# A ViT tower on eight cores: short tile beside tile 1, stacked 64-column transposes, a new order, and loads held to four outstanding

## The diff under test

1. Tiles 0 and 1 stand side by side in the packed load. Tile 0's product uses 128 columns (its 32 and 96 of tile 1), and its bank's further rows are not read.
2. Where a turn has two full tiles and starts with an even one (five of turn2, four of turn3), GpSimd puts the 64-column parts of both tiles beside each other, with two instructions for the odd tile, and one transpose turns both: three for two tiles instead of four. The even tile's part comes out on partitions 0 to 63, the odd tile's on 64 to 127, so ScalarE and VectorE evict n_b with one instruction per tile, and rounded values and rests stand the other way round for odd tiles. Weights of both halves (wq_lo_b, r_split) are then full, and two memsets and one subtraction fall away.
3. The copies of rounded values into n_c are made per turn and tile, not per part.
4. The sync engine waits for an earlier load before it issues certain loads.
5. PLAN and BANKS are new for all engines; one warm-up product falls away.

```diff
-FIRST_WARMS = [1, 1, 1]
+FIRST_WARMS = [1, 1, 0]
...
-    "embed": [0, 1, 2, 3, 4, 5, 7, 8, 10, 16, 20, 24, 28],
-    "turn2": [6, 9, 21, 25, 34, 55, 62],
-    "rows": [11, 12, 13, 18, 19, 26, 31, 32, 38, 41, 45, 48, 66, 67, 74],
-    "values": [14, 22, 35, 44, 54, 57, 61, 73],
-    "scores": [15, 17, 23, 27, 29, 33, 37, 40, 43, 46, 49, 52, 56, 60, 64, 68, 72, 75, 79, 82, 88, 92, 95, 100],
+    "embed": [0, 1, 2, 3, 4, 5, 7, 8, 9, 11, 21, 25, 41],
+    "turn2": [6, 10, 24, 26, 39, 55, 60],
+    "rows": [12, 13, 14, 18, 19, 28, 31, 32, 34, 44, 50, 51, 65, 67, 71],
+    "values": [15, 22, 38, 46, 53, 56, 63, 77],
+    "scores": [16, 20, 23, 27, 30, 33, 37, 40, 42, 45, 49, 52, 57, 62, 66, 70, 74, 78, 82, 86, 90, 93, 99, 102],
+    "router": [17],
...
-    "router": [50],
-    "turn3": [63, 65, 85, 87, 106, 109, 116],
+    "turn3": [59, 64, 80, 85, 109, 111, 114],
...
-    "copy_high": [18, 19, 22, 25],
+    "copy_high": [18, 19, 21, 22, 25, 28, 30],
...
+def stacked(kind, g):
+
+    tiles = TURNS[kind][g]
+    return len(tiles) == 2 and tiles[0] % 2 == 0 and tiles[0] > 0
...
+def copies(g):
+
+    if not stacked(2, g):
+        return [(slice(0, LO), turn_cols(2, g))]
+    return [(slice(LO * n, LO * n + LO), tile_cols(t)) for n, t in enumerate(TURNS[2][g])]
...
         def packed_tile(t, j):
-            start, count = (2 * EMBED, TT) if t else (2 * EMBED + 2 * TT, SHORT)
-            return first_sb[:, j // 2, start + count * (j % 2):start + count * (j % 2 + 1)]
+            start = 2 * EMBED + (SHORT + TT) * (j % 2) + SHORT * t
+            return first_sb[:, j // 2, start:start + TT]
...
             def tile(t):
 
+                if t == 3:
+                    sync.wait_ge(first_in[0], 16)
+                if t == 4:
+                    sync.wait_ge(first_in[2], 16)
+                if t >= 5:
+                    sync.wait_ge(x_in[t - 3], 16)
                 if t - X_RING >= 2:
                     sync.wait_ge(embedded, t + 1 - X_RING)
...
             def small_table(n):
+                sync.wait_ge(first_in[1], 16)
                 sync.dma_start(small_sb[:, :], small).then_inc(small_in, 16)
...
             def attention_weights(n):
+                sync.wait_ge(x_in[3], 16)
                 sync.dma_start(h1_all[:, 0:RAW_Q], raw[:, 0:RAW_Q]).then_inc(raw_q_in, 16)
...
                 first = turn_cols(kind, g).start
+                if stacked(kind, g):
+                    ident = piece("ident", TT)
+                    for n, t in enumerate(TURNS[kind][g]):
+                        pe.wait_ge(pool_xn[kind], t + 1)
+                        pe.transpose(ps[:, TT * n:TT * (n + 1)], slot_of(src, t)[:, 256 * n:256 * n + 128], ident)
+                    pe.transpose(ps[:, 256:256 + TT], slot_of(src, t)[:, 128:256], ident).then_inc(turned[kind], 1)
+                    return
...
                 act.activation(n_hi[:, cols], ps[:, 0:count], ACT.Copy)
-                act.activation(n_b[0:LO, cols], ps[0:LO, 256:256 + count], ACT.Copy).then_inc(act_hi[kind], 1)
+                if stacked(kind, g):
+                    for n, t in enumerate(TURNS[kind][g]):
+                        here = slice(LO * n, LO * n + LO)
+                        last = act.activation(n_b[here, tile_cols(t)], ps[here, 256:256 + TT], ACT.Copy)
+                else:
+                    last = act.activation(n_b[0:LO, cols], ps[0:LO, 256:256 + count], ACT.Copy)
+                last.then_inc(act_hi[kind], 1)
...
+                if stacked(k, g) and t % 2 == 1:
+                    pieces = [(256, slice(0, 128)), (EMBED, slice(128, EMBED))]
+                else:
+                    pieces = [(EMBED * (t % 2), slice(0, EMBED))]
...
             def biased(n):
 
                 t = BIAS_BY_DVE[n]
+                if n >= Y_RING:
+                    dve.wait_ge(dve_z, t - Y_RING + 1)
```

More of the change, by code:

```diff
@@ L46 @@
 WARMS = 6
-FIRST_WARMS = [1, 1, 1]
+FIRST_WARMS = [1, 1, 0]
 BETWEEN_WARMS = [1, 0, 0]
 PLAN = {
-    "embed": [0, 1, 2, 3, 4, 5, 7, 8, 10, 16, 20, 24, 28],
-    "turn2": [6, 9, 21, 25, 34, 55, 62],
-    "rows": [11, 12, 13, 18, 19, 26, 31, 32, 38, 41, 45, 48, 66, 67, 74],
-    "values": [14, 22, 35, 44, 54, 57, 61, 73],
-    "scores": [15, 17, 23, 27, 29, 33, 37, 40, 43, 46, 49, 52, 56, 60, 64, 68, 72, 75, 79, 82, 88, 92, 95, 100],
-    "heads": [30, 42, 47, 59, 71, 83, 94, 104],
-    "project": [36, 39, 51, 53, 58, 69, 76, 77, 89, 97, 99, 107, 108],
-    "router": [50],
-    "turn3": [63, 65, 85, 87, 106, 109, 116],
[L61 to L64, removed]
+    "embed": [0, 1, 2, 3, 4, 5, 7, 8, 9, 11, 21, 25, 41],
[4 more added lines that the diff above has]
+    "router": [17],
+    "heads": [29, 43, 48, 58, 69, 87, 94, 105],
+    "project": [35, 36, 47, 54, 61, 72, 73, 75, 91, 97, 98, 107, 108],
+    "turn3": [59, 64, 80, 85, 109, 111, 114],
+    "logits": [68, 89, 113, 118],
+    "spread": [76, 96, 117, 122],
+    "up": [79, 81, 83, 84, 100, 101, 103, 104, 119, 120, 121, 123, 124, 125, 128, 129],
+    "down": [88, 92, 95, 106, 110, 112, 115, 116, 126, 127, 130, 131, 132],
@@ L65 @@
     "set_zero": [0],
     "set_bias": [1],
[L67 to L99, removed]
[4 rows of a table removed]
@@ L104 @@
-    "rest_q": [10],
-    "rest_p": [15],
+    "stats1": [2, 3, 8, 13, 20, 25, 39, 41, 47, 57, 76, 86, 109],
+    "moments1": [4, 5, 14, 16, 22, 27, 44, 51, 52, 60, 83, 91, 110],
+    "weighted": [6, 7, 18, 19, 29, 32, 48, 54, 59, 64, 93, 103, 119],
+    "embedding": [9, 10, 21, 26, 34, 36, 58, 61, 71, 73, 99, 107, 120],
+    "stats2": [11, 12, 23, 30, 37, 42, 62, 65, 72, 79, 105, 111, 130],
+    "moments2": [15, 17, 28, 33, 38, 49, 69, 70, 84, 90, 115, 116, 132],
+    "biased": [24, 35, 40, 46, 50, 68, 78, 106],
@@ new lines @@
+    "set_scales": [31],
+    "low2": [43, 45, 81, 82, 104, 137, 141],
+    "clip_rows": [53, 55, 56, 66, 75, 85, 92, 94, 98, 122, 131, 144, 165, 171, 176],
+    "clip_values": [63, 97, 113, 126, 138, 143, 170, 193],
+    "clip_scores": [67, 74, 77, 88, 89, 95, 100, 108, 114, 124, 127, 135, 145, 147, 148, 164, 168, 174, 178, 180, 188, 202, 205, 206],
+    "set_router": [80],
+    "clip_heads": [87, 112, 123, 152, 155, 179, 195, 207],
+    "residual": [96, 102, 125, 134, 140, 159, 163, 166, 186, 198, 200, 208, 210],
@@ new lines @@
+    "stats3": [101, 118, 128, 136, 157, 160, 167, 169, 194, 199, 201, 209, 214],
+    "moments3": [117, 121, 129, 139, 158, 161, 172, 173, 197, 203, 204, 213, 215],
+    "set_sel": [133],
+    "low3": [142, 146, 175, 177, 216, 217, 226],
+    "choice": [149, 150, 151, 153, 154, 156, 162, 181, 182, 184, 185, 187, 189, 192, 219, 220, 221, 222, 223, 225, 227, 229, 230, 231, 232, 233, 234, 236],
+    "sum_exp": [183, 212, 237, 238],
+    "finish": [190, 191, 196, 211, 218, 224, 228, 235, 239, 240, 241, 242, 243],
@@ new lines @@
+    "round_q": [0],
+    "high2": [1, 3, 15, 16, 26, 40, 43],
+    "round_p": [2],
+    "rows_evac": [4, 5, 6, 9, 11, 18, 21, 22, 24, 31, 36, 37, 49, 51, 54],
+    "values_evac": [7, 13, 28, 33, 39, 41, 50, 68],
+    "relu": [8, 12, 14, 17, 20, 23, 25, 27, 29, 32, 35, 38, 42, 46, 48, 53, 55, 57, 61, 65, 67, 70, 72, 74],
+    "round_w": [10],
+    "heads_evac": [19, 30, 34, 45, 52, 66, 69, 76],
+    "high3": [44, 47, 59, 64, 79, 80, 81],
+    "spread_evac": [56, 71, 82, 86],
+    "gelu": [58, 60, 62, 63, 73, 75, 77, 78, 83, 84, 85, 87, 88, 89, 90, 91],
[4 rows of a table added]
@@ L106 @@
+    "rest_q": [11],
+    "rest_p": [17],
     "rest_w": [23],
[3 rows of a table removed]
-    "power": [47, 54, 55, 56, 57, 58, 59, 65, 72, 73, 74, 75, 76],
[3 rows of a table added]
+    "power": [45, 54, 55, 56, 57, 58, 65, 67, 72, 73, 74, 75, 76],
     "packed": [0, 1, 2],
@@ L116 @@
     "expert_weights": [15],
-    "copy_high": [18, 19, 22, 25],
-    "store": [20, 21, 23, 24, 26, 27, 28, 29, 30, 31, 32, 33, 34],
+    "copy_high": [18, 19, 21, 22, 25, 28, 30],
+    "store": [20, 23, 24, 26, 27, 29, 31, 32, 33, 34, 35, 36, 37],
     "relu_dve": [],
 }
-BANKS = [0, 1, 2, 3, 0, 1, 2, 3, 0, 1, 3, 2, 0, 1, 2, 0, 3, 2, 0, 1, 3, 2, 3, 0, 1, 2, 3, 0,
[3 rows of a table removed]
+BANKS = [0, 1, 2, 3, 0, 1, 2, 3, 1, 0, 3, 1, 2, 3, 0, 2, 1, 3, 0, 2, 3, 0, 2, 3, 2, 1, 0, 3,
[3 rows of a table added]
 PIECES = [("tok_b", EMBED), ("ln_w", EMBED), ("ln_b", EMBED), ("ident", TT), ("ramp", EXPERTS), ("bound", 6), ("scal", 5), ("b1", FC),
@@ L244, in turn_cols, with groups_of @@
     return slice(tile_cols(tiles[0]).start, tile_cols(tiles[-1]).stop)
+def stacked(kind, g):
+    tiles = TURNS[kind][g]
+    return len(tiles) == 2 and tiles[0] % 2 == 0 and tiles[0] > 0
 def turns_until(kind, col):
     return turn_of(kind, tiles_until(col) - 1) + 1
+def groups_of(p):
+    return sorted({turn_of(2, t) for t in PARTS[p]})
+def copies(g):
+    if not stacked(2, g):
+        return [(slice(0, LO), turn_cols(2, g))]
+    return [(slice(LO * n, LO * n + LO), tile_cols(t)) for n, t in enumerate(TURNS[2][g])]
 def tiles_of(kind, g):
@@ L345, in vit_tower_kernel @@
         h0 = sb("h0", [TT, NT, EMBED], f32)
```

(58 more changed lines are left out.)

## The computation

```python
h = layernorm(patches @ W.T + b) * ln_w + ln_b                 # 768 -> 192
q, k, v = fake_quant(layernorm(h) @ Wqkv.T)                    # 12 heads of 16, -4..3
attn = fake_quant(q @ k.T * 16**-0.5 / 196, 0..7)              # 196 tokens of an image
h = h + fake_quant(attn @ v) @ Wproj.T + bproj
xt = layernorm(h)                                              # mixture of 8 experts
p = softmax((xt @ enc_w + enc_b) @ sw_w + sw_b); e = argmax(p)
h = h + (gelu(xt @ w1[e] + b1[e]) @ w2[e] + b2[e]) * max(p)
```

## Where the time went without the edit

| | |
|---|---|
| median of 3 runs | 132.02 us |
| the profiled execution's own time | 129.29 us |
| spans of its cores | 126.0 to 127.1 us |
| TensorE busy (page) | 120.2 us, 95% |
| VectorE | 85.8 us, 68% |
| ScalarE | 80.5 us, 64% |
| GpSimd | 65.4 us, 52% |
| relu on ScalarE | 24 x 1.566 us |

### One profiled run, no edit

One profiled execution on the slowest core, in us unless ns is written; L12 is line 12 of the kernel. 1 busy time (PEld: TensorE's weight loads), 2 busy tenths in 40 slices (PEclk: granted clock), 3 DMA queues, 4 the chain that ended last, 5 costly groups with the idle time before them and its releaser, 6 DMA issues.

```text
span 126.4 us, 2984 instructions; the slowest of 8 cores (126.0 to 127.1 us)
## 1 busy us (share of the span) xinstructions
PE 120.2 (95%) x1072; PEld 100.1 (79%) x1072; DVE 85.8 (68%) x328; ACT 80.5 (64%) x118; POOL 65.4 (52%) x91
## 2 busy tenths in 40 slices
PE   5999999999999999899999898999999999999991
PEld 2244999999899888676877776789887899899990
DVE  3620669889699999979898799655785467163221
ACT  6940001366948799999999879994888610652500
POOL 8300246952989660017970007798897606959000
DMA  3999989991000000000000100001010020030101
GB/s 78 223 300 315 336 280 307 250 277 50 0 5 0 0 8 0 3 3 0 5 0 5 34 0 0 5 0 41 13 34 0 0 67 31 0 114 31 62 31 62
DMA packets 4845, 9.39 MB, mean 74 GB/s; under 512 B 600, under 2 KB 2456, under 8 KB 4832
## 3 DMA queue, kind: packets, MB, share of 16 engines
q1 hardware_dynamic: 4784, 9.18, 24.5%
q10 hardware_dynamic: 48, 0.04, 0.1%
HBM read 7.61 MB, written 1.20 MB: 70 GB/s over the span
## 4 chain that ended last, share of the span: by engine, by line
PE 71%; ACT 11%; issue 7%; DVE 6%; DMA 3%; ACTq 0%; DVEq 0%
PE ring_ps L562 18%; PE ring_ps L722 14%; PE ring_ps L710 12%; PE ring_ps L588 8%; ACT relu L798 7%; PE ring_ps L546 5%; DMA first_sb<-in_first 3%; PE scores_ps L632 3%; PE ring_ps L648 2%; ACT rows L782 2%; PE ring_ps L581 2%; PE scores_ps L538 2%; PE ring_ps L582 1%; PE ring_ps L680 1%; PE ring_ps L681 1%
## 5 line engine op out<-in xcount | busy, mean ns | idle before, releaser
L798 ACT ACTIVATE relu<-scores_ps,c_prob 98x1568 uint16<-98x1568 f32 x24 | 37.6, 1566 | 2.4 <-PE scores_ps L632 2.4
L862 POOL TENSOR_TENSOR rs<-mv_all,halfneg 128x2 f32<-128x2 f32 (+1 forms) x21 | 15.9, 772 | 24.4 <-DVE mv_all L1017 24.4
L562 PE MATMUL ring_ps<-first_sb,x_sb 128*128 128x192 f32 x132 | 23.3, 329 | 0.0
L883 POOL TENSOR_TENSOR expd<-econst,below 128x8 f32<-128x8 f32 x13 | 21.0, 1636 | 2.5 <-DVE below L1138 2.5
L562 PEld LDWEIGHTS ring_ps<-first_sb,x_sb 128*128 128x128 f32 x132 | 21.2, 190 | 0.6
L722 PE MATMUL ring_ps<-w_sb,hid 128*128 128x192 f32 x104 | 19.0, 330 | 0.0
L722 PEld LDWEIGHTS ring_ps<-w_sb,hid 128*128 128x128 f32 x104 | 16.7, 191 | 0.3
L856 POOL TENSOR_SCALAR nm<-mv_all 128x2 f32<-128x2 f32 (+1 forms) x14 | 4.6, 327 | 22.4 <-DVE mv_all L1017 22.3
L772 ACT ACTIVATE n_hi<-ring_ps 128x256 fp32r<-128x256 f32 (+2 forms) x14 | 5.0, 358 | 17.0 <-PE ring_ps L582 17.0
L1096 DVE TENSOR_SCALAR prob<-relu 98x1568 bf16<-98x1568 uint16 x24 | 13.5, 569 | 3.0 <-ACT relu L798 2.5
L826 ACT ACTIVATE hid<-ring_ps,small_sb 128x416 f32<-128x416 f32 (+3 forms) x16 | 9.1, 580 | 3.8 <-PE ring_ps L710 3.4
(11 more groups left out here) (157 smaller groups left out, 310.7 us busy)
## 6 DMA issues: line engine op xcount, KB each, us to landing
x_sb<-in_x SPq DMA_DIRECT2D x11, 384.0 KB, 8.0
out<-out_sb SPq DMA_DIRECT2D x12, 96.0 KB, 1.7
first_sb<-in_first SPq DMA_DIRECT2D x3, 352.0 KB, 6.6
h_all<-in_raw SPq DMA_DIRECT2D x1, 768.0 KB, 12.7
h_all<-in_raw SPq DMA_DIRECT2D x1, 512.0 KB
w_sb<-in_w SPq DMA_DIRECT2D x1, 384.0 KB
small_sb<-in_small SPq DMA_DIRECT2D x1, 367.5 KB, 10.3
n_c<-n_b SPq DMA_DIRECT2D x1, 128.0 KB, 2.2
```

Source lines behind the costliest of these rows:

```text
L562: last = pe.matmul(dst, x_sb[:, t % X_RING, j, :], token_weights(j), start=j == 0, stop=t in BIAS_BY_DVE and j == KC - 1)
L798: act.activation(relu16[:, u % 2], scores_ps[0:KEYS, :, 0:2 * SEQ], ACT.Relu, scale=c_prob[0:KEYS, :]).then_inc(relu_out, 1)
L862: pool.tensor_tensor(rs[k][:, tiles], mv[k][:, tiles, 1], halfneg[:, 0:tiles.stop - tiles.start], ALU.pow).then_inc(pool_rs[k], 1)
L883: pool.tensor_tensor(expd[:, t], econst[:, :], below[:, t], ALU.pow).then_inc(pool_exp, 1)
```

## Measured

New time over old: 1.0105, so slower.

The changed kernel is slower: the ratio to the kernel before is 1.0105 (95% interval 1.0068 to 1.0142), with medians of 132.13 us after and 131.39 us before over 12 runs each. The profiled execution had spans of 126.5 to 129.5 us on its eight cores, against 126.0 to 127.1 us before.

A forecast was written before the change was run, and what follows sets the result against it. It took TensorE to bound both ends and full ScalarE, with the chain through relu and VectorE, the middle. 132.0 - 0.5 (start) - 0.6 (transposes) - 1.0 (order) + 0.7 (extra evictions) = 130.6 us, range 128.6 to 132.9 us.

The forecast's parts named there:

- step on stacking: Two-tile turns: nine lose one transpose each, 1.0 us of TensorE; the sum took 0.6 us saved against 0.7 us for evictions.
- additional evictions: Middle turns: smaller ScalarE and VectorE writes add 0.18 and 0.15 us a turn, about 1.0 us; 0.7 us entered the sum.
- case for a slower kernel: Full stretch: extra ScalarE, VectorE, GpSimd instructions and later loads delay relu, TensorE's clock falls longer: 133.2 us; slower 0.20.
- The start: Kernel start: second first_sb load lands earlier, 0.3 us, and the filler at 9.6 us is dropped, 0.2 us.
- The order: Middle: tile 12's embedding moves behind the sixth to ninth scores, relu gets blocks up to 2 us earlier; 1.0 us gained.
- Loads later by the new load waits: Ahead of relu in the full stretch: loads arriving later, part of the route to 133.2 us; slower 0.20.
- the lower clock that it feared: Full stretch: TensorE pauses longer and its clock falls for longer, part of the route to 133.2 us; slower 0.20.

## Review

### Why the prediction was wrong

The prediction was 130.6 us, faster by 1.1%; the measured ratio is 1.0105, slower by 1.05%. Two parts of the change cost more than the rest gained.

- **The main cause is the stacked transposes.** The same kernel with its copies into n_c ahead of the first store has the ratio 1.002 with stacked turns and 0.9878 without: 1.4%, or about 1.9 us of 131. On cores with the full granted clock (a mean of 0.997 or more) the median span is 127.2 us with and 125.3 us without. In the old order the same switch moves the ratio from 1.0137 to 0.993, 2.0%. Stacking also splits the copy into n_c of each of five turns in two, which was not tried apart.
- **The step on stacking failed in its size.** It set 0.6 us saved on TensorE against 0.7 us for additional evictions, a cost of 0.1 us; measured are about 1.9 us. The price of one eviction was near enough (measured 2 x 267 for 371 ns on ScalarE and 2 x 289 for 418 ns on VectorE, so 0.32 us a turn), but the sum took too few of them. Its own 0.33 us a turn over five or six turns is 1.7 to 2.0 us, and it counted 1.0 us, which is ScalarE's part alone, and then 0.7 us. VectorE starts its part of a turn when ScalarE's is written (it waits 0.55 and 1.39 us for n_b in two turns on core 2), so the two add up. On the other side half of the 1.0 us of saved transposes is 0.5 us, not 0.6 us. Left out of the sum was GpSimd, which the prediction's case for a slower kernel had named: an odd tile's rows take 529 + 480 ns in two instructions for 597 ns in one, and TensorE waits 1.0 to 1.2 us for them.
- **How the 1.9 us divides stays open.** Behind the first relu stacking costs 1.0 us at full clock in the new order (94.7 to 93.7 us) and 2.9 us in the old one (98.4 to 95.5 us, one core each). In the new order the wait for GpSimd is gone without stacking, but a wait of 1.0 us for VectorE's n_b stands in its place. In the old order no wait of TensorE for these rows is listed on any core, and TensorE's waits for relu are 2.1 to 2.5 us with stacked turns and 0.8 to 1.4 us without, which points there at the evictions on ScalarE and VectorE. The Trainium skill, "Perfetto Trace Analysis", section "Optimizing Scalar/DVE Operations", says that each such instruction carries a data-access overhead and that larger operations can help where the engine is saturated. By that, splitting in a full stretch loses, and the trace agrees: half the columns take 267 of 371 ns.
- **A cost was missing: the copies into n_c behind the first store.** The prediction didn't read the sync engine's new order. Four copies whose values were written by 84.3 us are issued at 90.4 us, because the store ahead of them waits for the first finished tile; the up product then waits 0.3 to 1.2 us on every core. With the copies put ahead of the store alone the ratio falls from 1.0105 to 1.002, 0.85% or about 1.1 us, with intervals that just touch. The time from the first relu to the end, between 95.2 and 96.1 us on cores at full clock, becomes 94.7 us: 0.5 to 1.4 us less.
- **The start was mis-sized the safe way.** Counted were 0.5 us (0.3 for the load, 0.2 for the filler). Tiles 0 and 1 end 1.32 us sooner on core 2 (11.70 to 10.38 us). The load gives 0.20 us of it; most of the rest is that sixteen records with 128 columns take 3.12 us where 32-column and 128-column ones in turn took 4.00 us. Some of it is lost again, since TensorE now waits for tiles of x, up to 1.7 us on one core. With the order before and no stacked turns the first relu comes 1.4 us sooner on core 1, 1.0 us in the median of eight cores, and the ratio is 0.993.
- **The order was forecast to give 1.0 us, and it did so only beside stacked turns.** With them the new order moves the ratio from 1.0137 to 1.002, 1.2% or about 1.5 us. Without them it moves it from 0.993 to 0.9878 with intervals that overlap, and the full-clock cores have a median of 125.2 us in the old order and 125.3 us in the new one: no gain is shown. The step looked at tile 12's embedding, which moves behind more scores. It did not look at tile 9's, about 2.1 us of TensorE, which moves ahead of the first scores: the time from the first relu to the end gets shorter, 93.7 for 95.5 us at full clock, and the first relu comes later by about as much.
- **The load waits are neither the gain nor the loss.** Taken out of the changed kernel they leave 1.0107, put alone into the kernel before 0.9972 (0.9912 to 1.0031). The waits of TensorE for tiles of x looked like the cause of the slowest cores' time. They stand in each kernel with the shorter start, with the load waits and without, and in none with the old one.

By ratios: the start, the settings, the load waits and the order give -1.2%, stacked turns +1.4%, the copies behind the store +0.85%, together +1.05%. The prediction's case for a slower kernel, 132.0 to 133.2 us or +0.9%, came close in size. Its additional instructions on ScalarE, VectorE and GpSimd are the main cause. Loads later by the new load waits were not found, and the lower clock that it feared did not come either: a stretch of it is on one of eight cores of the changed kernel's profiled execution and was on three before.

### What to carry to other kernels

Count a saved TensorE instruction against what its new layout asks of every engine that feeds or empties it, and price small instructions by their fixed part: on GpSimd 64 columns took 480 ns and 192 took 597. In an engine that issues transfers in order, read each new order for a wait that stands ahead of a transfer whose data are ready: here one store at 90 us held four copies from 84 us. And when several parts move together, switch them one at a time, since here 1.2% of gain was hidden under 2.3% of loss.

### What the runs showed of the hardware that I had not expected

- With the short tile's product widened from 32 to 128 columns the stretch of embedding products got faster, not slower: sixteen records took 4.00 us (0.25 us each) before and 3.12 us (0.195 us each) after, on core 2 and at full clock. A load of 32 columns of weights itself took less, 108 ns for 190 ns. Why narrow weights in turn with wide ones are slow was not tried apart.
- TensorE's waits for tiles of x (x_sb) differ from core to core in one execution of the changed kernel, from none to 1.7 us, and do so with and without the load waits. The slowest core sets the time.
- One stretch at the lower granted clock, 0.83 over 10 us and 0.50 (1.2 of 2.4 GHz) from 72 to 75 us, shows as one gap between relus that is 1.39 us longer. From the first relu to the end it is 96.9 us for 95.5 us on the kernel with the old order and no stacked turns.
- How often the clock falls differs from kernel to kernel. On one chip 160 of 232 core spans of the kernel before had a mean granted clock under 0.997, and 22 of 112 of the changed kernel with its copies ahead of the store. Without stacked turns, on the other chip, it was 25 of 48, against 82 of 136 of the kernel before. Why was not tried.
